# A vision tower kernel whose residual stays in token rows and whose norms, MLP and channel attention share one stage

### What does this kernel compute?

```
h = sin/cos features of x @ W;  h = [cls; h]
# block 1, on layernorm(h) = y
y = y + (softmax over positions of 8 heads, with relative position terms)(rmsnorm(y)*norm1_w) @ wo + bo
y = y + gelu((rmsnorm(y)*norm2_w) @ w1 + b1) @ w2 + b2
h = h + y
# block 2, on z = layernorm(h)
q, k, v = split(z @ W1 + b);  per head of 16 channels: w = softmax(q.T @ k / sqrt(513)), 16 x 16
a = (w @ v.T as [12*16, 513], reshaped to [513, 192] without a transpose) @ W2 + b
y = globalnorm(a + z);  y = globalnorm(y + top-2 of 8 experts(y));  h = h + y
```

### Which lines change?

Tokenization keeps token rows: h goes to DRAM and y to a buffer in rows, and only h1 is transposed. Attention's output projection yields token rows, with the heads' outputs as the stationary operand, its bias carried by a row of ones; the class token's row is made later. The three blocks of third norm, MLP, fourth norm and channel attention are replaced by one block, `tail_phase`, whose engines follow a written order over the four images. Norm statistics are taken along the rows. The MLP's down product has the hidden values as stationary operand and adds to rows. Channel attention forms the Gram matrix of z (with a column of ones, 193 x 193) over the tokens, and from it, with the key and the query weights, each head's q.T @ k (`keys_of`, `gates_of`); the softmax weights are multiplied into the value weights (`mix_of`), and one product with z gives the output. The class rows go through small products of their own. The output stage transposes first and adds h in rows, straight from PSUM; the experts' stage is the same.

```diff
             def keep(b):
-                sp.wait_ge(h_out, b * 2 + 4)
-                sp.dma_start(s.h_kept[:, :, b, :], h_stage[:, :, :]).then_inc(kept, 16)
+                sp.wait_ge(tokens_done, b * 4 + 4)
+                sp.dma_start(s.h_kept[:, b], tokens[:, :, :]).then_inc(kept, 16)
...
+                stand_alone(dve, passed)
                 for m in range(4):
-                    dve.tensor_scalar(y_tok[:, m, :], tokens[:, m, :], mean_var[:, m, 0:1], inv[:, 0, m:m + 1],
+                    dve.tensor_scalar(s.y[:, bass.ds(i, 1), m, :].rearrange("p b n -> p (b n)"), tokens[:, m, :], mean_var[:, m, 0:1], inv[:, 0, m:m + 1],
                                       ALU.subtract, ALU.mult).then_inc(y_ready, 1)
...
-            def take_flips(i):
-                dve.wait_ge(kept, i * 16 + 16)
-                for c in range(2):
-                    dve.wait_ge(h_flipped, i * 2 + 2 + c + 1)
-                    dve.tensor_copy(h_stage[:, c, 1:L], flip[c][0:DC, :]).then_inc(h_out, 1)
-
...
-            def take_y(i):
-                for c in range(2):
-                    act.wait_ge(y_flipped, i * 2 + 2 + c + 1)
-                    act.copy(s.yT[:, c, bass.ds(i, 1), 1:L].rearrange("p b n -> p (b n)"), flip_y[c][0:DC, :]).then_inc(y_out, 1)
-
...
-            def turn_h(i):
-                turn_over(i, tokens, flip, tokens_done, h_flipped, h1_out, i * 2 + 2)
-
-            def turn_y(i):
-                turn_over(i, y_tok, flip_y, y_ready, y_flipped, y_out, i * 2 + 2)
-
             def turn_h1(i):
-                turn_over(i, h1_tok, flip, h1_ready, h1_flipped, h_out, i * 2 + 4)
+                turn_over(i, h1_tok, flip, h1_ready, h1_flipped, h1_out, i * 2 + 2)
 
             def image(b, first):
                 for g in range(NE):
                     group(b, g, first)
-                    if not first and g == 0:
-                        turn_h(b - 1)
-                    if not first and g == 5:
-                        turn_y(b - 1)
                     if not first and g == 6:
                         turn_h1(b - 1)
...
@@ attention_phase
                     pe.wait_ge(values_out, b * 4 + 2 + w + 1)
-                    for c in range(2):
+                    for j in range(2):
+                        i0 = 1 + 128 * (2 * w + j)
                         for hg in range(2):
-                            mm = pe.matmul(pairs[c][w][0:DC, 0:HALF], wo[:, hg, DC * c:DC * c + DC],
-                                           on[:, hg, w * HALF:w * HALF + HALF], start=hg == 0, stop=hg == 1)
-                        if w:
-                            mm.then_inc(wo_done, 1)
+                            mm = pe.matmul(pairs[0][w][:, D * j:D * j + D], on[:, hg, i0:i0 + 128], wo[:, hg, :], start=hg == 0, stop=hg == 1)
+                    mm.then_inc(wo_done, 1)
...
+            act.wait_ge(cls_kept, B)
+            act.activation(s.idle[:, :], s.ident[:, 0:1], ACT.Sqrt)
...
+                    dve.wait_ge(wo_done, b * 2 + w + 1)
+                    stand_alone(dve, passed)
+                    y = s.y[:, bass.ds(b, 1), 2 * w:2 * w + 2, :].rearrange("p b m n -> p (b m) n")
+                    dve.tensor_tensor(y, pairs[0][w][:, 0:2 * D].rearrange("p (m n) -> p m n", m=2), y, ALU.add).then_inc(image_done, 1)
...
@@ the whole of norm_phase, mlp_phase and channel_attention_phase is removed; tail_phase is new
+        UP, DOWN, CHAIN, P0, P1 = (0, 1), 2, 3, (4, 5), (6, 7)
+        bank = s.bank
...
+                    sp.wait_ge(o_out, b * 2 + c + 1)
+                    sp.dma_start(scratch[b, DC * L * c:DC * L * (c + 1)].rearrange("(p n) -> p n", n=L), oT[:, b % 2, c, 0:L]).then_inc(stored, 16)
+                sp.wait_ge(stored, 2 * 16 * (b + 1))
+                sp.dma_start(rows[:, b], scratch[b, 0:N * D].rearrange("(m p n) -> p m n", p=128, n=D)).then_inc(loaded[b], 16)
+                sp.dma_start(last_row[:, b, :], scratch[b:b + 1, N * D:L * D]).then_inc(loaded[b], 16)
...
+            def flip1(b):
+                for c in range(2):
+                    for m in range(4):
+                        if c == 0:
+                            pe.wait_ge(scaled, b * 4 + m + 1)
+                        mm = pe.transpose(bank[P0[c]][0:DC, 128 * m:128 * m + 128], yn[:, m, DC * c:DC * c + DC], s.ident[:, :])
+                    mm.then_inc(flipped1, 1)
...
+            def up(b, w):
+                n = 2 * b + w
+                pe.wait_ge(x_lo, b * 2 + 2)
+                for m in range(MC):
+                    if n * MC + m >= 2:
+                        pe.wait_ge(gelu_done, n * MC + m - 1)
+                    for t, (pw, px) in enumerate(TERMS):
+                        for c in range(2):
+                            mm = pe.matmul(bank[UP[(n * MC + m) % 2]][:, 0:N // 2], w1_parts[0:DC + c, pw, c, 128 * m:128 * m + 128],
+                                           x[0:DC + c, b % 2, px, c, N // 2 * w:N // 2 * w + N // 2], start=t == c == 0, stop=t == 2 and c == 1)
+                    mm.then_inc(up_done, 1)
...
+            def down(b, w):
+                n = 2 * b + w
+                pe.wait_ge(hidden_lo, n + 1)
+                for j in range(2):
+                    for m in range(MC):
+                        for t, (ph, pw) in enumerate(TERMS):
+                            mm = pe.matmul(bank[DOWN][:, D * j:D * j + D], hidden[:, w, ph, m, 128 * j:128 * j + 128], w2_parts[:, pw, m, :],
+                                           start=m == t == 0, stop=m == MC - 1 and t == 2)
+                mm.then_inc(down_done, 1)
...
+            def gram_of(b):
+                pe.wait_ge(z_ready, b * 4 + 4)
+                for k in range(2):
+                    out = bank[CHAIN][0:DC + k, DA * k:DA * k + DA]
+                    for m in range(4):
+                        pe.matmul(out, z_tok[:, b % 2, m, block_rows(k)], z_tok[:, b % 2, m, :], start=m == 0, stop=False)
+                    mm = pe.matmul(out, c_mask[:, b, block_rows(k)], c_z[:, :], start=False, stop=True)
+                mm.then_inc(gram_done, 1)
+
+            def flip2(b):
+                pe.wait_ge(z_ready, b * 4 + 4)
+                for c in range(2):
+                    for m in range(4):
+                        mm = pe.transpose(bank[P1[c]][0:DC, 128 * m:128 * m + 128], z_tok[:, b % 2, m, DC * c:DC * c + DC], s.ident[:, :])
+                    mm.then_inc(flipped2, 1)
+
+            def keys_of(b):
+                pe.wait_ge(gram_out, b + 1)
+                for i in range(2):
+                    for k in range(2):
+                        mm = pe.matmul(bank[CHAIN][0:DC + i, D * i:D * i + D], gram[0:DC + k, k, block_rows(i)], cw1[0:DC + k, k, D:2 * D],
+                                       start=k == 0, stop=k == 1)
+                mm.then_inc(keyed, 1)
+
+            def gates_of(b):
+                pe.wait_ge(keyed_out, b + 1)
+                for c in range(2):
+                    for k in range(2):
+                        mm = pe.matmul(bank[CHAIN][0:DC, DC * c:DC * c + DC], cw1[0:DC + k, k, DC * c:DC * c + DC],
+                                       keys[0:DC + k, k, DC * c:DC * c + DC], start=k == 0, stop=k == 1)
+                mm.then_inc(gated, 1)
...
+            def mix_of(b):
+                pe.wait_ge(turned_out, b + 1)
+                for k in range(2):
+                    for c in range(2):
+                        mm = pe.matmul(bank[CHAIN][0:DC + k, D * k + DC * c:D * k + DC * c + DC], cwvT[:, c, block_rows(k)], weightsT[:, c, :],
+                                       start=True, stop=True)
+                mm.then_inc(mixed, 1)
+
+            def mixed_values(b):
+                pe.wait_ge(mixed_out, b + 1)
+                pe.wait_ge(z_out_a, b + 1)
+                pe.wait_ge(z_out_d, b + 1)
+                for c, pair in enumerate((P0, P1)):
+                    for w in range(2):
+                        for k in range(2):
+                            mm = pe.matmul(bank[pair[w]][0:DC, 0:HALF], mix[0:DC + k, k, c, :], zT[0:DC + k, k, b, HALF * w:HALF * w + HALF],
+                                           start=k == 0, stop=k == 1)
+                    mm.then_inc(o_done, 1)
...
+            pe.wait_ge(x_lo, 6)
+            pe.wait_ge(z_out_a, 2)
+            pe.wait_ge(z_out_d, 2)
+            mixed_values(0)
+            pe.wait_ge(added_h, 5)
+            down(2, 1)
+            keys_of(1)
+            pe.wait_ge(o_out, 1)
+            flip1(3)
+            gates_of(1)
+            up(3, 0)
+            up(3, 1)
+            turn(1)
+            pe.wait_ge(o_out, 2)
+            flip2(2)
+            mix_of(1)
+            pe.wait_ge(added_h, 6)
+            down(3, 0)
+            pe.wait_ge(mixed_out, 2)
+            gram_of(2)
+            pe.wait_ge(x_lo, 8)
+            pe.wait_ge(z_out_a, 3)
+            pe.wait_ge(z_out_d, 3)
+            mixed_values(1)
...
+            def square(b):
+                for m in range(4):
```

(138 more changed lines are left out.)

1016 lines of the change are left out of this document (545 added, 471 removed).

### What does the profiler show before the change?

The page is one execution under the profiler, slowest core; times in us unless marked ns, Lnnn a source line. Parts: engine busy times, 40 slices in busy tenths (PEclk is TensorE's granted clock), DMA queues, the critical chain, the costliest instruction groups (busy, mean ns, idle before and its releaser), DMA issues. The chain is left out here.

```text
span 1096.6 us, 20742 instructions
## 1 busy us (share of the span) xinstructions
PE 963.2 (88%) x6744; PEld 831.3 (76%) x6744; DVE 735.7 (67%) x1643; ACT 660.9 (60%) x1183; POOL 134.6 (12%) x200
## 2 busy tenths in 40 slices
PE   5999999999988998898889788984978984999995
PEld 5899999999966765676577657752954663999995
DVE  7899979899445864686478648755554347475655
ACT  5767847677346965896588748854531223576553
POOL 1000000000000431143124402431000000000000
PEclk9999999999978999999989998996997997799997
DMA  7011101199115961594268436824000221513102
GB/s 244 21 53 34 53 10 34 53 149 158 36 39 164 287 176 44 180 294 137 65 185 281 121 91 196 267 78 108 1 1 1 58 58 56 133 48 93 47 0 58
DMA packets 81522, 112.67 MB, mean 103 GB/s; under 512 B 11033, under 2 KB 42562, under 8 KB 81362
## 3 DMA queue, kind: packets, MB, share of 16 engines
q1 hardware_dynamic: 81458, 111.93, 37.9%
HBM read 61.06 MB, written 47.68 MB: 99 GB/s over the span
## 5 line engine op out<-in xcount | busy, mean ns | idle before, releaser
L417 PE MATMUL psum<-w,feat 128*128 128x192 f32 x960 | 168.4, 331 | 14.0 <-ACT feat L336 10.3
L417 PEld LDWEIGHTS psum<-w,feat 128*128 128x128 f32 x960 | 157.1, 192 | 14.8 <-issue 10.3
L803 POOL TENSOR_SCALAR a_scores<-a_scores,a_inv 112x514 f32<-112x514 f32 (+1 forms) x160 | 112.9, 706 | 291.6 <-DVE a_inv L1149 291.5
L1134 DVE CUSTOM_DVE_ANT_0 a_scores<-psum,a_bias 112x514 f32<-112x514 f32 (+1 forms) x160 | 109.9, 689 | 51.1 <-PE psum L876 43.6
L1026 ACT ACTIVATE a_scores<-a_scores,a_least 112x514 f32<-112x514 f32 (+1 forms) x160 | 116.6, 729 | 14.2 <-DVE a_least L1134 13.5
L889 PE MATMUL psum<-ident,a_scores 112*112 112x112 f32 (+1 forms) x800 | 103.1, 261 | 14.6 <-DVE a_probsT L1144 9.9
L435 PE MATMUL psum<-w_parts,parts 128*128 128x384 f32 x368 | 112.8, 371 | 3.3 <-DVE parts L228 2.9
L336 ACT ACTIVATE feat<-turn 128x1024 f32<-128x1024 f32 (+1 forms) x60 | 58.4, 974 | 87.7 <-DVE turn L211 54.1
L876 PE MATMUL psum<-a_kh,a_q 128*112 128x258 f32 (+1 forms) x320 | 102.5, 340 | 6.7 <-DVE a_q L1104 4.2
L889 PEld LDWEIGHTS psum<-ident,a_scores 112*112 112x112 f32 (+1 forms) x800 | 78.5, 137 | 35.3 <-POOL a_scores L803 16.6
L437 PE MATMUL psum<-w_parts,parts 128*128 128x192 f32 x384 | 96.5, 251 | 0.0
(11 more groups left out here) (223 smaller groups left out, 1801.7 us busy)
## 6 DMA issues: line engine op xcount, KB each, us to landing
shear<-a_pos SPq DMA_DIRECT2D x128, 224.9 KB, 3.8
a_bias<-shear SPq DMA_DIRECT2D x128, 224.4 KB, 3.9
shear<-zero SPq DMA_DIRECT2D x20, 448.9 KB, 15.8
e_fc<-in_e_fc_dram SPq DMA_DIRECT2D x16, 336.0 KB, 4.2
x<-in_xT_dram SPq DMA_DIRECT2D x20, 256.0 KB, 2.7
e_proj<-in_e_proj_dram SPq DMA_DIRECT2D x8, 576.0 KB, 5.4
shear<-a_pos SPq DMA_DIRECT2D x32, 130.5 KB
a_bias<-shear SPq DMA_DIRECT2D x32, 130.3 KB
```

The source lines that it names most:

```text
L417: mm = pe.matmul(sums[m][:, 0:D], feat[:, r, j, 0, 128 * m:128 * m + 128], w[:, k, :], start=begins, stop=ends)
L803: pool.tensor_scalar(row, row, inv[0:TILES[g % NT][1], g % TT:g % TT + 1], 1.0, ALU.mult, ALU.mult).then_inc(weighed, 1)
L1134: dve.tensor_tensor_reduce(halves(scores[0:r, g % TT, 0:PADL]), psum2(score_pair(g), r), halves(bias[0:r, g % MR, :]), -1.0 / 8, BIG, ALU. ...
```

### What were the times without the change?

| | |
|---|---|
| median of 3 runs | 1107.72 us |
| lowest, highest | 1096.93, 1109.86 us |
| profiled execution, its own time | 1098.38 us |
| its span | 1096.6 us |
| mean granted TensorE clock | 0.946 |
| TensorE busy | 963.2 us (88%) |
| VectorE busy | 735.7 us (67%) |
| ScalarE busy | 660.9 us (60%) |
| GpSimd busy | 134.6 us (12%) |
| DMA traffic | 112.67 MB |

### What was predicted before the run?

The prediction took tokenization as bound by TensorE, the tail as four barriered stages with TensorE busy 143.1 of 176.4 us, and output as a handoff chain; 15 + 2 + 33 + 3 = 53 us off 1107.7 gave 1055 us, range 1030 to 1078.

### Did it help?

New time over old: 0.968, so faster.

The changed kernel takes 1067.1 us (median of 4 runs, 1065.5 to 1069.6) against 1102.3 us (4 runs of the kernel before, 1095.8 to 1109.9): a ratio of 0.968, 95% interval 0.960 to 0.976. The span of the profiled execution went from 1096.6 to 1067.8 us; the changed kernel's profiled execution was the slowest of its four, so the spans differ by less than the medians.

What follows compares the result with a forecast made beforehand.

Steps and rivals of the forecast that it cites:

- four gains: Whole kernel: tokenization 15, attention's output projection 2, tail 33 and output 3 us, together 53 us off 1107.7.
- Tokenization, forecast 15 us: Tokenization: 64 transposes of h and y go, at 261 ns each about 17 us, nearly all on the path; 15 taken.
- Attention's output projection, forecast 2 us: Attention: the output projection goes from 257 to 192 columns a product, saving 2 us.
- The tail, forecast 33 us: Third norm to channel attention: 176.4 us becomes a stage of 143, TensorE work falling from 143 to 103, saving 33.
- Channel attention's products: Tail: a 193x193 Gram chain and one value product replace the old products, by columns about 60 to 39 us.
- The norms' products: Tail: the norms' mean, variance and replication products go, 7.6 + 6.9 + 13.4 = 28 us.
- 40 idle: Tail: 40 us not busy, from handoffs, table loads, a head of some 6 us and an uncovered end near 15.
- a few for the better clock: Tail: TensorE's busy time, about 108 us after the change, falls to 103 through a better clock.
- The 64 new transposes of the stage: Tail: 64 new transposes count against the savings, 17 us.
- The down product: Tail, MLP: the down product saves perhaps 3 us.
- Output, forecast 3 us: Output stage, a 13.6 us chain of handoffs: loses ScalarE's copies and the separate additions, saving 3 us.
- The way to the other side: Merged stage: fixed order stalls each image, stage 205 us, kernel near 1120; within 2% 0.06, slower 0.02.

### Why was the prediction right in direction and too large in size?

The forecast was 1055 us, 53 us less, as the sum of four gains; the kernel takes 1067.1 us, inside the range of 1030 to 1078 us. The medians differ by 35 us, about two thirds of the forecast, and the profiled spans by 28.8. That the total lies inside the range is owed in part to errors that cancel, named below. The main cause of the gain is that TensorE has less work between attention and the experts: counted at full clock 106.9 us in place of 128.8, and that stretch went from 179.4 to 156.8 us. About half of the work that went is the two norms' products, 19.4 us at full clock, and half is channel attention's, some 20 us; new transposes (8.4) and the class token's own products (8.9) add back some 17. That the norms' work lay on the path is shown by changing it: with these products issued twice in the kernel before (17.2 us more work at full clock) the stretch grew by 12.8 us, and idle time took up only 1.5. That channel attention's share counted as fully is argued from this and was not tried alone.

- Tokenization, forecast 15 us for 64 transposes, measured 7.4. The mechanism was right: with them put back it took 309.3 us again. The size was wrong because the mean duration of one transpose, 261 ns, was taken as its cost. Transposes overlap each other; the busy time of these 64 over their count is 150 ns, which makes 9.6 us. The row used for the price held a better number as well: 103.1 us for 800, 129 ns each, 8.2 us for 64.
- Attention's output projection, forecast 2 us. Its products' busy time fell from 15.8 to 12.5 us, and the stage's work at full clock by 1.9 us, but the stage was 4.8 us longer in the profiled execution. Most of that is the clock, which cost 4.1 us more there; idle time rose by 2.7 us. In eight traces 22.9 to 39.7 us of the stage's products fell in half-clock stretches, and the stage took 427 to 435 us whatever the kernel. The 2 us can't be seen in the time of the stage.
- The tail, forecast 33 us, measured 22.6. Channel attention's products went from 60 to 40 us, as forecast from their columns (39). The norms' products are gone, but 17.0 of their 28 us had been read at half clock: at full clock they are 19.4 us. The stage was put at 143 us, 103 busy and 40 idle, and took 156.8, 128.1 busy and 28.7 idle. So idle time was put 11 us too high, which hides nearly half of the 25 us by which busy time was put too low. By luck, not by the reasoning, the sum is off by 14 us only. Four terms were off.
  - The clock. TensorE's 103 us had "a few for the better clock" taken off; the 128.1 measured are 106.9 us of work at full clock and 21.2 us lost to the half clock. The clock went the other way: mean 0.84 after 0.90, half clock costing 21.2 us in place of 14.3, and 16.6 in another trace of the same stage. This is the largest miss. Without GpSimd's additions of h, y and the bias the stage took 146.7 us and the whole kernel 1055.6 us, with nearly the same idle time of TensorE and 9.8 us less lost to the half clock. The additions run in the first 30 us of the stage, and VectorE's scalings there took up to 3658 ns where their median is 316. How the additions lower the clock stays open.
  - The class token's rows, about 12 us of small products (4.5 into the Gram matrices, 3.8 up, 0.9 down, the rest projections and turns), weren't priced. With most of them left out, 7.4 us of work at full clock, the stage was 6.4 us shorter, but 3.1 us of that is a lesser loss to the half clock, and TensorE's idle time rose by 4.1 us. So they lay on the path in part only.
  - The 64 new transposes of the stage were put at 17 us, by the same mean duration as in tokenization. They were busy 11.6 us (6.5 and 5.1), 8.4 at full clock. This error is to the other side, and it about makes up for the class rows: that the work came out at 106.9 us, near the 103 forecast, is luck.
  - The down product was to save 3 us by going from 256 to 192 columns. At full clock its 144 records were 18.6 us before and are 17.8 after. Its stationary operand grew from 96 to 128 columns, and a group's loads fill nearly all of its time: 20.4 us of loads beside 21.4 of products, and 17.5 beside 18.6 before. That the longer loads ate the saving is likely, but was not tried alone. The Trainium skill, "TensorE: Matmul & The Clock Gate", section "LDWEIGHTS (loading the stationary operand)", says that a load takes time by its columns. The traces agree: at full clock the median load of these groups took 161 ns at 96 columns and 192 ns at 128.
- Output, forecast 3 us by leaving out ScalarE's copies and separate additions, measured 3.8; ScalarE was busy 2.9 us there in place of 7.8.
- The way to the other side, a fixed order that stalls every image on its softmax chain and a stage of 205 us, did not come. Moving the turn of two images' softmax weights directly behind the products that it waits on, without another image's products between, left the stage at 156.1 us: the turns waited 5.5 us, the products behind them 6.3 us less. How much the dropped barriers gave was not tried alone; idle time fell by 7.6 us as the net of all old and new waits.

### What carries over to other kernels?

Price an operation of a pipelined engine by its group's busy time over its count, at the clock of that stretch, and not by the mean of one: the latter was about twice too large here. Count work at full clock apart from what the half clock costs: the second part went from 16.6 to 21.2 us for the same code. When work is rewritten into another layout, list the remainder that no longer fits the tiles (here one token row of 513): its products, 4 to 193 columns wide, kept TensorE busy as long as the transposes that were added (12 us). Side work on GpSimd at the head of a merged stage isn't free even when nobody waits for its results: 16.5 us of it, for which TensorE and VectorE waited nowhere in the trace, cost 7 to 10 us of the stage and 11.5 us by the medians. When work is left out, look at where the engine waits then: of 7.4 us of small products removed, about half came back as idle time.

### What was not expected of the hardware?

- A VectorE scaling of 128x192 f32, 301 to 316 ns when alone, took up to 3658 ns beside a GpSimd memset of 1x4112 elements (3.53 us). A memset that reads nothing held it as well as an addition did (1887 ns beside an addition of 1.96 us).
- The changed kernel's merged stage began with 30.7 us at half clock in two traces, though TensorE was busy 26.4 of its first 33 us in one of them. In two other traces, one of them of a merged stage with the same code, it was 17.1 us with more half clock after a break of 3.4; with 38 more transposes there it had a break of 6.8 us, and without GpSimd's additions it was 13.7 us. In those first 33 us 26.1 us of TensorE's busy time was at half clock, which costs 13 us, against 6.6 us of waits. And waits aren't all of it: from 755 to 765 us TensorE was never idle and the granted clock stayed at half.

```profile
755.00:760.00 5.00, 5.00 (x26) 5.00 (x25) 5.00 (x9) 2.06 (x5) 4.65 (x6) 0.50 0.00 0
760.00:765.00 5.00, 5.00 (x25) 5.00 (x25) 3.01 (x4) 0.38 (x2) 4.72 (x5) 0.50 0.00 0
```

- Attention, 430 us of nearly the same instructions, took 427 to 435 us from trace to trace, with 22.9 to 39.7 us of its products at half clock.
